# A recommender's two-layer network on one core: first user tiles transposed one by one, second-order totals taken group by group

## The edit

The user rows of the first group's two tiles get a semaphore each; each tile is transposed, rounded and given its rest alone, with the two halves of group 1's projection between them on TensorE. GpSimd adds the totals of each group by themselves, from group 0 on, after its gathers. ScalarE squares and sums the totals of every group: those of group g - 2 in pass g of its loop, between `fm_scale(g)` and `seed(2 * g + 4)`, those of groups 4 and 5 behind the loop. VectorE's reduction over groups 0 to 5 and GpSimd's squares go. Seed 6 moves to pass 2, `fm_scale(6)` ahead of seed 15, and VectorE's plain comparison (`plain_hot`) behind `sum_projection`.

```diff
--- before.py
+++ after.py
@@ -24,7 +24,6 @@
 SMALL = 4
 REST_COLS = EMB + SMALL
 FM_COLS = TAB_COLS + REST_COLS
-TAIL = TILES - 2 * TILES_PER_GROUP
 ALONE = TILES - 2
 
 
@@ -43,7 +42,6 @@
     i32 = mybir.dt.int32
     ALU = mybir.AluOpType
     ACT = mybir.ActivationFunctionType
-    AX = mybir.AxisListType.X
 
     ctx = ExitStack()
     with ctx:
@@ -121,9 +119,8 @@
         small = sb("small", [P, TILES, SMALL])
         fm_rest = sb("fm_rest", [P, TILES, EMB])
         fm_total = sb("fm_total", [P, TILES, EMB])
-        fm_sq = sb("fm_sq", [P, TILES, EMB])
         norm_out = sb("norm_out", [P, TILES, EMB])
-        total_out = sb("total_out", [P, TILES - TAIL, EMB])
+        total_out = sb("total_out", [P, TILES, EMB])
         sum_sq = sb("sum_sq", [P, TILES])
         user_norm = sb("user_norm", [P, TILES])
         scale2 = sb("scale2", [P, TILES])
@@ -167,6 +164,8 @@
         out_rows_in = sem("out_rows_in")
         scale_c_in = sem("scale_c_in")
         user_in = [sem(f"user_in{g}") for g in range(GROUPS)]
+        first_user_in = sem("first_user_in")
+        first_xa_ready = sem("first_xa_ready")
         fm_rows_in = sem("fm_rows_in")
         out_done = sem("out_done")
 
@@ -217,7 +216,6 @@
         user_norm_done = sem("user_norm_done")
         users_added = sem("users_added")
         totals_ready = sem("totals_ready")
-        squares_ready = sem("squares_ready")
         sum_sq_done = sem("sum_sq_done")
         half_done = sem("half_done")
         base_done = sem("base_done")
@@ -305,13 +303,7 @@
                     nc.gpsimd.indirect_dma_start(
                         out=user_rows[:, t, :], out_offset=None, in_=user_emb,
                         in_offset=bass.IndirectOffsetOnAxis(ap=emb_idx[:, t:t + 1], axis=0),
-                    ).then_inc(user_in[t // TILES_PER_GROUP], 16)
-
-            def add_rest(ts, count):
-
-                nc.gpsimd.tensor_tensor(out=fm_rest[:, ts, :], in0=fm_small[:, ts, SMALL:SMALL + EMB],
-                                        in1=user_rows[:, ts, :], op=ALU.add).then_inc(users_added, 1)
-                pool.wait_ge(users_added, count)
+                    ).then_inc(first_user_in if t == 0 else user_in[t // TILES_PER_GROUP], 16)
 
             nc.gpsimd.memset(fold_bias[:], 0.0).then_inc(bias_zeroed, 1)
             pool.wait_ge(emb_idx_ready, 1)
@@ -326,17 +318,15 @@
                 ).then_inc(fm_rows_in, 16)
 
             for g in range(GROUPS):
-                pool.wait_ge(user_in[g], 16 * TILES_PER_GROUP)
-            pool.wait_ge(fm_taken, GROUPS - 2)
-            add_rest(slice(0, TAIL), 1)
-            nc.gpsimd.tensor_tensor(out=fm_total[:, 0:TAIL, :], in0=fm_sum[:, 0:TAIL, :],
-                                    in1=fm_rest[:, 0:TAIL, :], op=ALU.add).then_inc(totals_ready, 1)
-            pool.wait_ge(totals_ready, 1)
-            nc.gpsimd.tensor_tensor(out=fm_sq[:, 0:TAIL, :], in0=fm_total[:, 0:TAIL, :],
-                                    in1=fm_total[:, 0:TAIL, :], op=ALU.mult).then_inc(squares_ready, 1)
-            for g in range(GROUPS - 2, GROUPS):
+                if g == 0:
+                    pool.wait_ge(first_user_in, 16)
+                    pool.wait_ge(user_in[0], 16)
+                else:
+                    pool.wait_ge(user_in[g], 16 * TILES_PER_GROUP)
                 pool.wait_ge(fm_face_done, g + 1)
-                add_rest(tiles(g), g - (GROUPS - 2) + 2)
+                nc.gpsimd.tensor_tensor(out=fm_rest[:, tiles(g), :], in0=fm_small[:, tiles(g), SMALL:SMALL + EMB],
+                                        in1=user_rows[:, tiles(g), :], op=ALU.add).then_inc(users_added, 1)
+                pool.wait_ge(users_added, g + 1)
                 pool.wait_ge(fm_taken, g + 1)
                 nc.gpsimd.tensor_tensor(out=fm_total[:, tiles(g), :], in0=fm_sum[:, tiles(g), :],
                                         in1=fm_rest[:, tiles(g), :], op=ALU.add).then_inc(totals_ready, 1)
@@ -379,9 +369,16 @@
                                      ACT.Copy).then_inc(vis_rest_done, 1)
 
             def inputs_hi(g, parity):
-                act.wait_ge(xa_ready, g + 1)
+                act.wait_ge(xa_ready, g)
                 act.wait_ge(vis_summed, g + 1)
                 nc.scalar.activation(r(xa_hi[:, parity, :]), inputs_of(g), ACT.Identity,
+                                     bias=visb).then_inc(xa_hi_done, 1)
+
+            def first_inputs_hi(t):
+                tc = slice(t * P, (t + 1) * P)
+                act.wait_ge(first_xa_ready, t + 1)
+                act.wait_ge(vis_summed, 1)
+                nc.scalar.activation(r(xa_hi[:, 0, tc]), inputs_of(0)[:, tc], ACT.Identity,
                                      bias=visb).then_inc(xa_hi_done, 1)
 
             def fm_scale(g, parity):
@@ -397,7 +394,11 @@
 
             def user_norms(g):
 
-                act.wait_ge(user_in[g], 16 * TILES_PER_GROUP)
+                if g == 0:
+                    act.wait_ge(first_user_in, 16)
+                    act.wait_ge(user_in[0], 16)
+                else:
+                    act.wait_ge(user_in[g], 16 * TILES_PER_GROUP)
                 for t in range(g * TILES_PER_GROUP, (g + 1) * TILES_PER_GROUP):
                     last = nc.scalar.activation(norm_out[:, t, :], user_rows[:, t, :], ACT.Square,
                                                 accum_out=user_norm[:, t:t + 1])
@@ -405,9 +406,9 @@
 
             def total_norms(g):
 
-                act.wait_ge(totals_ready, g - (GROUPS - 2) + 2)
+                act.wait_ge(totals_ready, g + 1)
                 for t in range(g * TILES_PER_GROUP, (g + 1) * TILES_PER_GROUP):
-                    last = nc.scalar.activation(total_out[:, t - TAIL, :], fm_total[:, t, :], ACT.Square,
+                    last = nc.scalar.activation(total_out[:, t, :], fm_total[:, t, :], ACT.Square,
                                                 accum_out=sum_sq[:, t:t + 1])
                 last.then_inc(sum_sq_done, 1)
 
@@ -458,7 +459,8 @@
             act.wait_ge(w1_in, 16)
             nc.scalar.activation(r(w1_hi[:]), w1_raw[:], ACT.Copy).then_inc(w1_hi_done, 1)
             visual_hi(1, 1)
-            inputs_hi(0, 0)
+            first_inputs_hi(0)
+            first_inputs_hi(1)
             w2_split(0)
             first_hi(0)
             first_hi(1)
@@ -497,8 +499,11 @@
                     act.wait_ge(scale_c_in, 16)
                     fm_scale(0, 0)
                 else:
+                    if g == 2:
+                        seed(6)
                     seed(2 * g + 3)
                     fm_scale(g, parity)
+                    total_norms(g - 2)
                     seed(2 * g + 4)
                 hidden_hi(g + 1, 1 - parity, 0)
                 if g == 1:
@@ -508,13 +513,14 @@
                 if g == 1:
                     fm_scale(1, 1)
                     seed(5)
-                    seed(6)
                 user_norms(g)
 
             inputs_hi(GROUPS - 1, 1)
+            fm_scale(GROUPS - 2, 0)
             seed(TILES - 1)
-            fm_scale(GROUPS - 2, 0)
             seed(TILES)
+            total_norms(GROUPS - 4)
+            total_norms(GROUPS - 3)
             user_norms(GROUPS - 2)
             user_norms(GROUPS - 1)
             fm_scale(GROUPS - 1, 1)
@@ -573,9 +579,16 @@
                                         in1=vis_rest[EMB:P, :], op=ALU.add).then_inc(vis_summed, 1)
 
             def inputs_lo(g, parity):
-                dve.wait_ge(xa_hi_done, g + 1)
+                dve.wait_ge(xa_hi_done, g + 2)
                 nc.vector.scalar_tensor_tensor(out=r(xa_lo[:, parity, :]), in0=inputs_of(g), scalar=visb,
                                                in1=xa_hi[:, parity, :], op0=ALU.add,
+                                               op1=ALU.subtract).then_inc(xa_lo_done, 1)
+
+            def first_inputs_lo(t):
+                tc = slice(t * P, (t + 1) * P)
+                dve.wait_ge(xa_hi_done, t + 1)
+                nc.vector.scalar_tensor_tensor(out=r(xa_lo[:, 0, tc]), in0=inputs_of(0)[:, tc], scalar=visb,
+                                               in1=xa_hi[:, 0, tc], op0=ALU.add,
                                                op1=ALU.subtract).then_inc(xa_lo_done, 1)
 
             def hidden_lo(g, parity, j):
@@ -646,8 +659,9 @@
             sum_projection(0)
             dve.wait_ge(w1_hi_done, 1)
             nc.vector.tensor_tensor(r(w1_lo[:]), w1_raw[:], w1_hi[:], ALU.subtract).then_inc(w1_lo_done, 1)
+            first_inputs_lo(0)
             visual_lo(1, 1)
-            inputs_lo(0, 0)
+            first_inputs_lo(1)
             w2_rest(0)
             first_lo(0)
             first_lo(1)
@@ -688,11 +702,14 @@
                 else:
                     output_dots(2 * g)
                     visual_lo(g + 2, parity)
+                    merge_scale(g + 2, parity)
+                    scaled_hot(g + 2, parity)
                     fm_take(g, parity)
-                    make_hots(g + 2, parity)
```

(34 more changed lines are left out.)

## The computation

```python
cols = [user_id, hour, gender, age, attribute]        # offset into one vocabulary
linear_part = fm_w[:, cols].sum(axis=2).T + fm_b
user = user_emb[user_id]
hr = hour_emb[hour]
face = jnp.stack([gender_emb[gender], attr_emb[attribute], age_emb[age]], axis=1)
face = scale[:, None, :] * jnp.tanh(face)
embeddings = jnp.concatenate([user[:, None, :], hr[:, None, :], face], axis=1)
so = jnp.square(embeddings.sum(axis=1)) - jnp.square(embeddings).sum(axis=1)
second_order = 0.5 * so.sum(axis=1)
fm = linear_part + second_order[:, None]
vis = visual @ visu_w.T + visu_b
x = jnp.concatenate([embeddings.reshape(B, 5 * FACE_K), vis], axis=1)
x = jax.nn.relu(x @ w1.T + b1)
x = jax.nn.relu(x @ w2.T + b2)
x = x @ w3.T + b3
return jax.nn.softmax(fm + x, axis=1)
```

## The kernel as it stood

| | |
|---|---|
| median of 3 runs | 90.05 us |
| the profiled execution | 89.76 us, span 87.5 us |
| TensorE busy | 80.7 us (92% of the span) |
| VectorE, ScalarE, GpSimd busy | 60.4, 49.4, 40.2 us |
| TensorE's granted clock | full in all slices |
| chain that ended last | PE 67%, DVE 24%, ACT 4%, issue 3% |
| TensorE, idle before the first user transposes | 0.54 us, at 11.36 us |
| TensorE's waits late in the span | 0.28 us ahead of the second layer at 69.25 us (for h_lo), 0.34 us ahead of the lookups at 72.63 us |
| group 0 to 5 totals on GpSimd (three operations) | 64.38 to 69.83 us |
| ScalarE, square of one tile's totals | 0.26 us |

### One profiled run, no edit

The page is one execution under the profiler, slowest core; times in us unless marked ns, Lnnn a source line. Parts: engine busy times, 40 slices in busy tenths (PEclk is TensorE's granted clock), DMA queues, the critical chain, the costliest instruction groups (busy, mean ns, idle before and its releaser), DMA issues.

```text
span 87.5 us, 1382 instructions
## 1 busy us (share of the span) xinstructions
PE 80.7 (92%) x451; PEld 66.4 (76%) x451; DVE 60.4 (69%) x152; ACT 49.4 (56%) x150; POOL 40.2 (46%) x48
## 2 busy tenths in 40 slices
PE   4999989999999999699999999999999898999930
PEld 1356668779789878598799878978898668888920
DVE  1715979995799997795549554955399958185751
ACT  1717659678875845983747464756475071970210
POOL 3476000878777777877787730000059804131210
PEclk9999999999999999999999999999999999999999
DMA  0999998999999998831111010000000000000000
GB/s 5 272 299 215 321 224 293 407 399 355 223 222 143 60 31 26 24 14 1 1 8 1 1 1 0 0 0 0 7 0 0 0 0 0 0 0 0 0 0 8
DMA packets 5351, 7.79 MB, mean 89 GB/s; under 512 B 1633, under 2 KB 2145, under 8 KB 5346
## 3 DMA queue, kind: packets, MB, share of 16 engines
q1 hardware_dynamic: 4320, 7.18, 23.7%
q0 software_dynamic: 1024, 0.54, 17.8%
q10 hardware_dynamic: 2, 0.00, 0.0%
HBM read 7.71 MB, written 0.02 MB: 88 GB/s over the span
## 4 chain that ended last, share of the span: by engine, by line
PE 67%; DVE 24%; ACT 4%; issue 3%; ACTq 0%; DVEq 0%
PE ps_l L838 9%; PE ps_l L840 8%; PE ps_l L841 8%; PE ps_l L885 6%; DVE dot_sink L607 4%; DVE h_lo L583 4%; DVE hot_scaled L555 3%; PE ps_h L793 3%; DVE hot L550 3%; PE ps_h L794 3%; PE ps_h L800 3%; PE ps_h L801 3%; PE ps_h L804 3%; PE ps_xa L776 2%; PE ps_l L858 2%
## 5 line engine op out<-in xcount | busy, mean ns | idle before, releaser
L305 POOL DMA_INDIRECT user_rows<-user_emb,emb_idx x16 | 16.2, 1013 | 13.5 <-DMA w_raw<-w 7.1
L838 PE MATMUL ps_l<-w_hi,h_hi 128*128 128x512 f32 x52 | 21.2, 407 | 0.3 <-DVE h_lo L583 0.3
L840 PE MATMUL ps_l<-w_lo,h_hi 128*128 128x512 f32 x52 | 20.5, 395 | 0.0
L841 PE MATMUL ps_l<-w_hi,h_lo 128*128 128x512 f32 x52 | 20.5, 394 | 0.0
L323 POOL DMA_INDIRECT fm_rows<-fm_user,fm_idx x16 | 15.2, 949 | 4.9 <-issue 4.9
L607 DVE SCALAR_TENSOR_TENSOR dot_sink<-ps_l,w_diff 128x512 f32<-128x512 f32 x13 | 8.9, 688 | 10.6 <-PE ps_l L841 10.6
L433 ACT ACTIVATE ps_l<-out_b 128x512 f32<-128x512 f32 x15 | 9.0, 598 | 5.3 <-DVE dot_sink L607 5.3
L841 PEld LDWEIGHTS ps_l<-w_hi,h_lo 128*128 128x128 f32 x52 | 9.8, 188 | 2.4
L312 POOL TENSOR_TENSOR fm_rest<-fm_small,user_rows 128x128 f32<-128x128 f32 (+1 forms) x3 | 2.8, 946 | 18.9 <-DVE fm_sum L597 13.4
L838 PEld LDWEIGHTS ps_l<-w_hi,h_hi 128*128 128x128 f32 x52 | 9.8, 188 | 2.2 <-issue 0.4
L840 PEld LDWEIGHTS ps_l<-w_lo,h_hi 128*128 128x128 f32 x52 | 9.8, 188 | 1.7
(11 more groups left out here) (149 smaller groups left out, 168.2 us busy)
## 6 DMA issues: line engine op xcount, KB each, us to landing
vis_in<-visual SPq DMA_DIRECT2D x8, 256.0 KB, 7.7
lookup_in<-lookup_inputs SPq DMA_DIRECT2D x8, 256.0 KB, 8.5
w_raw<-w SPq DMA_DIRECT2D x4, 256.0 KB, 6.7
out_b<-out_rows SPq DMA_DIRECT2D x1, 768.0 KB, 8.5
fold_w_sb<-fold_w SPq DMA_DIRECT2D x1, 512.0 KB, 3.6
user_rows<-user_emb,emb_idx POOLq DMA_INDIRECT x16, 8.9
w_raw<-hidden_w SPq DMA_DIRECT2D x1, 256.0 KB, 4.3
fm_rows<-fm_user,fm_idx POOLq DMA_INDIRECT x16, 3.4
```

The lines of the kernel that those rows point to most:

```text
L305: nc.gpsimd.indirect_dma_start(out=user_rows[:, t, :], out_offset=None, in_=user_emb, in_offset=bass.IndirectOffsetOnAxis(ap=emb_idx[:, t: ...
L838: nc.tensor.matmul(o, hi, r(w2_hi[:, k, :]), start=(k == 0 and tile < ADDED_TILES), stop=False, skip_group_check=True)
L840: nc.tensor.matmul(o, hi, r(w2_lo[:, k, :]), start=False, stop=False, skip_group_check=True)
L841: last = nc.tensor.matmul(o, r(h_lo[:, parity, k, tc]), r(w2_hi[:, k, :]), start=False, stop=(k == KT - 1), skip_group_check=True)
```

## On the chip

Slower: a run takes 14.9% more time than it did.

| | before | after |
|---|---|---|
| median | 89.94 us (6 runs, 89.13 to 90.59) | 103.45 us (6 runs, 102.26 to 104.19) |
| ratio to before | | 1.1485, 95% interval 1.1392 to 1.1577 |
| span of the profiled execution | 87.5 us | 100.5 us |
| TensorE busy | 80.7 us (92%) | 82.0 us (82%) |
| chain that ended last | PE 67%, DVE 24% | PE 43%, POOL 28%, issue 10%, DMA 8% |

The kernel became 14.9% slower, by 13.5 us of medians and 13.0 us of spans.

What follows compares the result with a forecast made beforehand. TensorE was taken to set the pace before, then to be held by ScalarE's wait for GpSimd's totals: 90.05 + 12.7 (wait) - 0.6 (end) + 2.0 (slow TensorE) = 104.2 us, range 101.8 to 105.8.

Steps and rivals of the forecast that it cites:

- The main cause: ScalarE's pass 2: squares of group 0's totals wait for GpSimd, which issues its 32 gathers before any total; slower 0.96.
- The size of the wait: Middle of the kernel: last gather ends at 51.0 us, TensorE reaches group 3's second layer near 54.8, not 42.08: +12.7 us.
- TensorE's slow stretch: After 12 us without work TensorE is slow as at the start, 0.43 against 0.22 us a matmul: +2.0 us, an estimate.
- The gain at the end: At the end, the 0.3 us wait at the lookups and about as much at h_lo go: -0.6 us.
- The long additions on GpSimd: At the end, they no longer overlap VectorE's hot comparisons; with fm_scale ahead of a seed, -0.6 us.
- The front: First user tiles, near 11 us: TensorE's idle half microsecond ahead of the first transposes goes, but is lost in the wait.
- the other case that the prediction gave: GpSimd's gathers do not hold back group 0's totals; only front's 0.5 and end's 0.6 us count: about 89.2 us; faster 0.03.

## Looking back

### Why the prediction was right, and which of its steps missed

**The main cause, right.** The changed kernel took 103.45 us against 89.94 because ScalarE, in pass 2 of its loop, waits for group 0's totals, and GpSimd adds these only behind its 32 gathers: four from 3.4 us on, a wait of 6.3 us for weights to land, and from 14.6 us on 28 more, one about every 1.25 us, of which the last ended at 50.2 us. ScalarE waited 14.9 us; its rounding of group 3's hidden rows and its copy of the next group's projection stood behind that wait in program order, so TensorE stood still for 12.5 us. Three runs show it. With the squares moved to passes 4 and 5, all work kept, the kernel took 87.78 us. With the squares left in place and the gathers of linear weights moved behind the totals, it took 88.10 us. With only four of these gathers moved, it took 98.71 us, 4.7 us less than the changed kernel, 1.2 us for each gather.

**The size of the wait, right, with two small errors that nearly cancel.** Forecast: the last gather ends at 51.0 us, TensorE reaches group 3's second layer near 54.8 instead of 42.08 us, +12.7 us. Trace: the last gather ended at 50.2 us, 0.8 us earlier, but from the end of the two additions to the second layer it took 3.3 us (51.3 to 54.59) and not 2.8, as the transposes, which the forecast did not list, took 0.6 us of it. The second layer started at 54.59, +12.5 us.

**TensorE's slow stretch, right in kind, somewhat too large.** Forecast +2.0 us, from the 0.43 us of a 512-column matmul at the start of the span. Behind the gap the granted clock was 0.51 of full from 54.0 to 57.6 us; seven such matmuls started 0.43 us apart and later ones 0.23, which are the two levels of 1.2 and 2.4 GHz. Seven times 0.2 is 1.4 us. With 56 warm-up matmuls in the gap the clock stayed full, the stretch from the transposes to the lookups took 3.03 instead of 4.64 us, and the kernel 101.55 us: 1.6 us in the trace, 1.9 in medians. The Trainium skill, TensorE: Matmul & The Clock Gate, Part 1: The HAM clock gate, says that an idle array runs at 1.2 GHz and a busy one at 2.4; the trace agrees, with a granted clock of 0.51 behind the gap and 1.00 before it.

**The gain at the end, too small.** Forecast -0.6 us, for two waits of TensorE of 0.28 and 0.34 us near 69 and 72 us that go. They went. From the tenth second-layer matmul of group 3 to the last of group 7's first tile it was 36.65 us before (44.18 to 80.83) and 35.64 after (58.09 to 93.73), so 1.0 us came back there. All of it is these two waits, which the forecast read too small. A matmul's row lasts 0.40 us while the next starts 0.23 us after it, and the idle time in brackets counts only from the row's end, so what a wait costs is read from start to start. The second of them, before and after:

```profile
71.89 0.40 PE L841 MATMUL ps_l<-w_hi,h_lo 128*128 128x512 f32 x1
72.63 0.44 PE L825 MATMUL ps_fm<-tab_all,hot 128*128 128x200 f32 x2 [0.34 <-DVE fm_sum L597]
...
85.30 0.40 PE L866 MATMUL ps_l<-w_hi,h_lo 128*128 128x512 f32 x1
85.53 0.36 PE L850 MATMUL ps_fm<-tab_all,hot 128*128 128x200 f32 x2
```

That is 0.74 against 0.23 us, 0.5 us for an idle time of 0.34. At the first, from the lookups to the second matmul behind them, it was 1.05 us before (68.52 to 69.57) and 0.54 after (82.43 to 82.97), 0.5 us for an idle time of 0.28.

The long additions on GpSimd did hold VectorE up in the kernel before, as its timeline and GpSimd's show; the first two rows are the same instructions one group earlier:

```profile
55.62 0.35 DVE L550 TENSOR_SCALAR hot<-lookup_in,early 128x256 fp32r<-128x256 int32 x1
55.89 0.48 DVE L555 SCALAR_TENSOR_TENSOR hot_scaled<-lookup_in,early,scale_part 128x256 fp32r<-128x256 int32 x1
...
64.51 1.94 DVE L550 TENSOR_SCALAR hot<-lookup_in,early 128x256 fp32r<-128x256 int32 x1
66.38 2.13 DVE L555 SCALAR_TENSOR_TENSOR hot_scaled<-lookup_in,early,scale_part 128x256 fp32r<-128x256 int32 x1
...
64.38 1.92 POOL L312 TENSOR_TENSOR fm_rest<-fm_small,user_rows 128x768 f32<-128x768 f32 x1 [13.38 <-DVE fm_sum L597]
66.38 1.84 POOL L332 TENSOR_TENSOR fm_total<-fm_sum,fm_rest 128x768 f32<-128x768 f32 x1
```

With totals group by group and the squares later, the same comparison took:

```profile
67.00 0.35 DVE L558 TENSOR_SCALAR hot<-lookup_in,early 128x256 fp32r<-128x256 int32 x1
```

Each of the two VectorE instructions lasted about as long as the GpSimd addition beside it (1.94 beside 1.92 us, 2.13 beside 1.84). The Trainium skill, SBUF — State Buffer, Who interferes with whom, states that the two engines share a pair of ports: a VectorE instruction in a mode that takes both pairs, or one with two inputs in SBUF while GpSimd reads SBUF, contends with GpSimd, and the second to issue is blocked until the first has finished. This trace agrees: GpSimd's first addition started at 64.38 us, ahead of the comparison at 64.51, which then took 1.94 against 0.35 us. Which mode the comparison ran in no row shows. And whether the wait at the lookups went by the shorter additions or by `fm_scale(6)`'s place ahead of the seed is not shown, as no run has one without the other.

**The front, wrong.** The prediction counted 0.5 us for the first two user tiles handled one by one, hidden by the wait. Alone on the kernel before, this part made no difference (ratio 1.0003, 0.9961 to 1.0045). TensorE starts its first transpose without idling, but the second then waits 0.53 us for VectorE's rest of the first tile and the projection's second half 0.23 us more. The idle time moved.

**A gain left out.** The prediction gave no term to seed 6 (the bias put into a second-layer bank), moved from ScalarE's pass 1 to pass 2. In the kernel before that seed idled ScalarE for 2.29 us with group 3's inputs queued behind it, and TensorE waited for them at 36 us: 0.81 us by its row, 0.97 from start to start (1.17 us from the lookups at 34.83 to the first layer at 36.00, and 0.20 with the seed moved). Moved alone, it took the kernel to 88.31 us, ratio 0.9842 (0.9792 to 0.9893). In the changed kernel this gain lies ahead of the long wait, which takes it up, so the forecast time did not suffer; the other case that the prediction gave, 89.2 us without the wait, did (its two terms, 0.5 and 0.6 us off 90.05, give 88.95 and not 89.2): with all the squares later, so that ScalarE's long wait is gone, the kernel takes 87.8 us. From start to start the three waits are 0.97 + 0.5 + 0.5 = 2.0 us of that gain, and the ratio says 2.2 us (interval 1.2 to 3.2). The two profiled executions lie only 1.4 us apart (spans of 87.5 and 86.1 us), as the one with the squares later lost 0.6 us at 24 us, where it waited for the user rows of group 2 to land.

So the sum came out by 12.5 + 1.4 - 1.0 = 12.9 us in the trace, 13.0 us of spans and 13.5 us of medians, against 14.1 forecast.

### What to carry to other kernels

Before a wait is put into an engine's program, follow the program of the engine that answers it up to that instruction: a long stream of cheap issues ahead of it (here 32 gathers at 1.25 us) is invisible as long as nobody needs what stands behind. A result needed early goes ahead of the stream or is asked for late; both gave back the whole loss here. And one queued wait that releases nothing urgent (seed 6) should not stand ahead of work that another engine needs next: moving that single instruction gave 1.4 us, the rebuilt front nothing. What a wait costs TensorE is the time between the starts around it, less what it is without the wait; the idle time of a row was 0.16 to 0.23 us less here.

### What the runs showed of the hardware

TensorE was slow again behind 6.33 us without work as it was behind 12.55, but not behind 1.64 us after 56 matmuls (rows of 0.39 to 0.40 us a matmul from the second on, against 0.63 in the slow stretches). The length of one wait does not settle it: near the front of the kernel with four gathers moved the granted clock fell to 0.51 from 13.0 to 16.4 us, behind waits of 0.92 and 0.70 us with 1.6 us of work between them, while in the changed kernel, with only the second of them and 0.5 us long, it stayed full. From 38 to 50 us of the changed kernel, with VectorE idle, GpSimd's gathers took 0.94 us each and 0.30 us between them; with VectorE and the large transfers at work, from 14 to 30 us, most took the same and some up to 1.29 us.
